# First layer norm of a macaron block: eight of twelve input pieces from GpSimd's DMA queue, transposes among the products

### What does this kernel compute?

```python
x = x + 0.5 * ffn(layernorm(x)); x = x + attn(layernorm(x)); x = x + 0.5 * ffn(layernorm(x))   # x: 2 x 4096 x 4096, f32

def ffn(x):
    probs = softmax(x @ W_router.T)                     # 8 experts
    p, idx = top_k(probs, 2); p = p / sum(p)
    combine = einsum('nk,nke->ne', p, onehot(idx, 8))
    h = einsum('nd,erd->ner', x, A)                     # rank 16 for each expert
    expert = einsum('ner,eor->no', h * combine[:, :, None], B) * 2.0
    return x @ W_base.T + b_base + expert

def attn(x):
    Q, K, V = x @ Wq.T, x @ Wk.T, x @ Wv.T               # 32 heads of 128 for Q, one for K and V
    Qr, Kr = rope(Q), rope(K)
    return sliding_window_sigmoid_attention(Qr, Kr, V, 512) @ Wo.T
```

### Which lines change?

Five small constants are loaded from ScalarE's queue instead of SyncE's. Pieces 0 to 3 of `x` stay on SyncE's queue, in buffers 4, 5 (the room of `xc[1]`), 1 and 2; pieces 4 to 11 are issued by GpSimd, piece 4 at the start (buffer 0), the others when the piece before them in their buffer is normalised, piece 11 into the staging buffers behind the cast of the experts' B. GpSimd also clears the two accumulators. Weight tile 2 is loaded before the low-rank weights. VectorE normalises ten pieces with one gating among them, then the last two. On TensorE the transposes of pieces 4 to 9 stand among the groups of products, and on ScalarE square roots, copies and casts are put in an order that fits. The lines that only declare semaphore names are left out here.

```diff
@@ -176,7 +176,9 @@
     usm = [att.f32(8) for _ in range(2)]
 
     x2v = XCR[2].again().f32(8192)
-    xbuf = [KVR.again().f32(4096), x2v[:, 0:4096], x2v[:, 4096:8192], SGR.again().f32(4096)]
+    x1v = XCR[1].again().f32(8192)
+    xbuf = [KVR.again().f32(4096), x2v[:, 0:4096], x2v[:, 4096:8192], SGR.again().f32(4096),
+            x1v[:, 0:4096], x1v[:, 4096:8192]]
     up0 = XCR[0].again().f32(8192)
     x2s = [up0[:, 4096 + k * 1024:4096 + (k + 1) * 1024] for k in range(4)]
     x2s += [x2v[:, k * 1024:(k + 1) * 1024] for k in range(8)]
@@ -210,7 +213,7 @@
 
 
     TK, TV, TQ, TO, TF = 32, 33, 34, 66, 98
-    halves = [(0, 0), (0, 1), (1, 0), (1, 1), ("wa", 0), ("wa", 1), (2, 0), (2, 1), ("bs", 0), ("bs", 1)]
+    halves = [(0, 0), (0, 1), (1, 0), (1, 1), (2, 0), (2, 1), ("wa", 0), ("wa", 1), ("bs", 0), ("bs", 1)]
     halves += [(k, hf) for k in range(3, TO + 7) for hf in range(2)] + [("wa2", 0), ("wa2", 1)]
     halves += [(TO + 7, 0), (TO + 7, 1), ("bs2", 0), ("bs2", 1)]
     halves += [(k, hf) for k in range(TO + 8, TF + 32) for hf in range(2)]
@@ -283,7 +286,7 @@
         tile_last[TQ + h] = ("mq", 2 * h + 1)
 
 
-    xslot = [0, 1, 2, 0, 1, 2, 0, 1, 2, 0, 3, 0]
+    xslot = [4, 5, 1, 2, 0, 1, 2, 0, 1, 2, 0, 3]
 
 
     x1_seq = [(t, c) for t in (2, 0, 1) for c in range(0, NC, 2)]
@@ -338,18 +341,12 @@
 
 
     def sync(sy):
-        sy.dma_start(out=eyef, in_=eye_h).then_inc(*up("cst", 0, 16))
-        sy.dma_start(out=bh, in_=bb_h).then_inc(*up("cst", 1, 16))
-        sy.dma_start(out=vmf, in_=vm_h).then_inc(*up("cst", 2, 16))
-        sy.dma_start(out=a01, in_=a01_h).then_inc(*up("cst", 3, 16))
-        sy.dma_start(out=rst, in_=wr_h).then_inc(*up("cst", 4, 16))
-
         def half(*key):
             m = HALF[key]
             if m >= 2:
                 sy.wait_ge(*at("cast", m - 2))
             if m in (10, 11):
-                sy.wait_ge(*at("normed", 10))
+                sy.wait_ge(*at("normed", 11))
             sy.dma_start(out=stg[m % 2], in_=half_src(key)).then_inc(*up("stg%d" % (m % 2), m, 16))
 
         def tile(k):
@@ -358,11 +355,6 @@
 
         def piece(i):
             k = xslot[i]
-            if i == 10:
-                sy.wait_ge(*at("cast", HALF[("bs", 1)]))
-            earlier = [j for j in range(i) if xslot[j] == k]
-            if earlier:
-                sy.wait_ge(*at("normed", earlier[-1]))
             sy.dma_start(out=xbuf[k][:, 0:2048], in_=xp_h[i][:, 0:2048]).then_inc(*up("xa%d" % k, i, 16))
             sy.dma_start(out=xbuf[k][:, 2048:4096], in_=xp_h[i][:, 2048:4096]).then_inc(*up("xb%d" % k, i, 16))
 
@@ -412,23 +404,17 @@
             piece(i)
         tile(0)
         tile(1)
+        tile(2)
         half("wa", 0)
         half("wa", 1)
-        tile(2)
-        for i in range(4, 8):
-            piece(i)
         half("bs", 0)
         half("bs", 1)
         for n in range(4):
             residual(n)
-        for i in range(8, 12):
-            piece(i)
-            if i > 8:
-                residual(i - 5)
-        for n in range(7, 10):
+        for n in range(4, 7):
             residual(n)
         tile(3)
-        for n in range(10, 13):
+        for n in range(7, 13):
             residual(n)
         tile(4)
         tile(5)
@@ -584,8 +570,19 @@
 
 
     def gpsimd(q):
+        for i in range(4, 12):
+            k = xslot[i]
+            earlier = [j for j in range(i) if xslot[j] == k]
+            if earlier:
+                q.wait_ge(*at("normed", earlier[-1]))
+            if i == 11:
+                q.wait_ge(*at("cast", HALF[("bs", 1)]))
+            q.dma_start(out=xbuf[k][:, 0:2048], in_=xp_h[i][:, 0:2048]).then_inc(*up("ya%d" % k, i, 16))
+            q.dma_start(out=xbuf[k][:, 2048:4096], in_=xp_h[i][:, 2048:4096]).then_inc(*up("yb%d" % k, i, 16))
+            if i == 4:
+                q.memset(f1["acc1"], 0.0)
+                q.memset(f1["acc2"], 0.0).then_inc(*up("acczero", "f1"))
         q.wait_ge(*at("acczero", "f1"))
-        q.drain()
 
         last_sum = {}
 
@@ -769,35 +766,55 @@
             a.activation(f["acc1"][:, tk(t)], bank(mb), ACT.Copy)
             a.activation(f["acc2"][:, tk(t)], bank(mb), ACT.Square).then_inc(*up("meanback", (stage, t)))
 
-        for i in range(3):
-            deviation(i)
-            turned(i)
+        a.dma_start(out=eyef, in_=eye_h).then_inc(*up("cst", 0, 16))
+        a.dma_start(out=bh, in_=bb_h).then_inc(*up("cst", 1, 16))
+        a.dma_start(out=vmf, in_=vm_h).then_inc(*up("cst", 2, 16))
+        a.dma_start(out=a01, in_=a01_h).then_inc(*up("cst", 3, 16))
+        a.dma_start(out=rst, in_=wr_h).then_inc(*up("cst", 4, 16))
+        deviation(0)
+        turned(0)
+        deviation(1)
+        turned(1)
         cast(0, 0)
+        deviation(2)
+        turned(2)
+        cast(0, 1)
         deviation(3)
+        cast(1, 0)
         turned(3)
-        cast(0, 1)
-        tile(1)
+        cast(1, 1)
+        deviation(4)
+        cast(2, 0)
+        deviation(5)
+        turned(4)
+        cast(2, 1)
         a.wait_ge(*at("cst", 4))
         a.activation(f1["ar"][:, :, 128:136], resh(rst, (NC, 8)), ACT.Copy)
+        deviation(6)
+        turned(5)
         cast("wa", 0)
         cast("wa", 1)
-        tile(2)
-        gate("f1", 0)
-        hwcopy("f1", 0)
-        for i in range(4, 8):
-            deviation(i)
-            turned(i)
+        deviation(7)
+        turned(6)
         cast("bs", 0)
         cast("bs", 1)
+        deviation(8)
+        turned(7)
+        gate("f1", 0)
+        deviation(9)
+        hwcopy("f1", 0)
         for of in range(3):
             sq("f1", of, 0)
-        deviation(8)
         gate("f1", 1)
         hwcopy("f1", 1)
+        deviation(10)
+        a.wait_ge(*at("normed", 9))
+        turned(8)
+        deviation(11)
+        turned(9)
         for of in range(3):
-            deviation(9 + of)
-            turned(8 + of)
             sq("f1", of, 1)
+        turned(10)
         turned(11)
         tile(3)
         gate("f1", 2)
@@ -935,8 +952,6 @@
         v.tensor_copy(vmb, vmf)
         v.drain()
         v.tensor_scalar(bh, bh, 0.5, None, ALU.mult)
-        v.memset(f1["acc1"], 0.0)
-        v.memset(f1["acc2"], 0.0).then_inc(*up("acczero", "f1"))
 
         def normalise(i):
 
@@ -944,9 +959,9 @@
             x = xbuf[k]
             for g in range(8):
                 if g == 0:
-                    v.wait_ge(*at("xa%d" % k, i))
+                    v.wait_ge(*at(("xa%d" if i < 4 else "ya%d") % k, i))
                 if g == 4:
-                    v.wait_ge(*at("xb%d" % k, i))
+                    v.wait_ge(*at(("xb%d" if i < 4 else "yb%d") % k, i))
                 v.bn_stats(stats[j][:, g, :], x[:, g * 512:(g + 1) * 512])
             v.drain()
             v.bn_aggr(meanvar[j], stats[j]).then_inc(*up("moments", i))
@@ -1022,17 +1037,16 @@
             v.wait_ge(*at("meanback", (stage, t)))
             v.tensor_tensor(a2, bank(sb), a2, ALU.subtract).then_inc(*up("varback", (stage, t)))
 
-        for i in range(4):
+        for i in range(10):
             normalise(i)
-        gating("f1", 0)
-        for i in range(4, 8):
-            normalise(i)
+            if i == 8:
+                gating("f1", 0)
         for of in range(3):
             evac("f1", of, 0)
-        normalise(8)
         gating("f1", 1)
+        normalise(10)
+        normalise(11)
         for of in range(3):
-            normalise(9 + of)
             evac("f1", of, 1)
         gating("f1", 2)
         for of in range(3):
@@ -1337,24 +1351,28 @@
             turn(i)
         pe.wait_ge(*at("turned", (3, 3)))
         products(("f1", 0, 0), xc[0], 0)
+        turn(4)
         products(("f1", 1, 0), xc[0], 1)
+        turn(5)
+        products(("f1", 2, 0), xc[0], 2)
+        turn(6)
         lowranks(0)
-        products(("f1", 2, 0), xc[0], 2)
+        turn(7)
+        pe.wait_ge(*at("turned", (7, 3)))
+        products(("f1", 0, 1), xc[1], 0)
         gtrans("f1", 0)
-        for i in range(4, 8):
-            turn(i)
-        lowranks(1)
         pe.wait_ge(*at("cast", HALF[("bs", 1)]))
         for of in range(3):
             bias(("f1", of, 0))
-        products(("f1", 0, 1), xc[1], 0)
+        lowranks(1)
+        products(("f1", 1, 1), xc[1], 1)
         gtrans("f1", 1)
-        bias(("f1", 0, 1))
         turn(8)
-        for of in (1, 2):
-            products(("f1", of, 1), xc[1], of)
+        products(("f1", 2, 1), xc[1], 2)
+        turn(9)
+        for of in range(3):
             bias(("f1", of, 1))
-            turn(8 + of)
+        turn(10)
         turn(11)
         lowranks(2)
         products(("f1", 0, 2), xc[2], 0)
```

More of the change, by code:

```diff
@@ L193, in program @@
              "c2v", "c2p"]
-    NAMES += ["stg%d" % k for k in range(2)] + ["xa%d" % k for k in range(4)] + ["xb%d" % k for k in range(4)]
+    NAMES += ["stg%d" % k for k in range(2)] + ["xa%d" % k for k in range(6)] + ["xb%d" % k for k in range(6)]
```

(1 more changed line is left out.)

### What did one profiled run look like?

One profiled execution on the slowest core, in us unless ns is written; L12 is line 12 of the kernel. 1 busy time (PEld: TensorE's weight loads), 2 busy tenths in 40 slices (PEclk: granted clock), 3 DMA queues, 4 the chain that ended last, 5 costly groups with the idle time before them and its releaser, 6 DMA issues.

```text
span 2604.4 us, 38955 instructions; the slowest of 8 cores (2585.8 to 2604.4 us)
## 1 busy us (share of the span) xinstructions
PE 2402.8 (92%) x12994; PEld 1166.3 (45%) x12994; DVE 986.5 (38%) x2581; ACT 946.4 (36%) x1066; POOL 613.6 (24%) x602
## 2 busy tenths in 40 slices
PE   3568999999999569999999999999999898999999
PEld 2444444444444224455445454444444344444444
DVE  5561111111113348888888888401010052222222
ACT  3432322222222215555555555443333232322221
POOL 0021544444442211111111111344444221000000
PEclk8789999999999779999999999999999999999999
DMA  6943655555575853333333333577777885766763
GB/s 213 291 139 117 224 174 173 176 174 171 170 238 172 264 162 98 98 98 99 103 101 103 100 98 98 186 270 254 227 232 232 265 287 165 248 225 212 227 222 111
DMA packets 115762, 469.90 MB, mean 180 GB/s; under 512 B 13680, under 2 KB 13936, under 8 KB 78192
## 3 DMA queue, kind: packets, MB, share of 16 engines
q1 hardware_dynamic: 97648, 408.69, 51.0%
q0 software_dynamic: 17920, 58.73, 5.7%
HBM read 408.65 MB, written 58.72 MB: 179 GB/s over the span
## 4 chain that ended last, share of the span: by engine, by line
PE 59%; DVE 16%; DVEq 9%; DMA 6%; issue 6%; ACT 2%; SPq 1%; POOL 0%; ACTq 0%; POOLq 0%
PE PS L1302 54%; DVEq L1153 5%; DVE arena L1156 3%; DVE arena L1162 3%; DVEq L1161 2%; DVE arena L1084 2%; DVE arena L1154 2%; DVE arena L1158 2%; PE PS L1274 1%; PE PS L1314 1%; DMA arena<-wo 1%; DMA arena<-wb 1%; DMA arena<-x1h 1%; ACT arena L722 1%; ACT arena L706 1%
## 5 line engine op out<-in xcount | busy, mean ns | idle before, releaser
L1302 PE MATMUL PS<-arena 128*128 128x512 bf16 x7104 | 1571.6, 381 | 10.8 <-DVE arena L1018 2.8
L1302 PEld LDWEIGHTS PS<-arena 128*128 128x128 bf16 x7104 | 696.6, 98 | 854.8 <-issue 26.3
L706 ACT ACTIVATE arena<-arena 128x2048 bf16<-128x2048 f32 (+1 forms) x268 | 449.1, 1697 | 495.3 <-PE PS L1302 232.4
L1465 PE MATMUL PS<-arena 128*128 128x512 bf16 x2048 | 555.9, 380 | 0.0
L858 ACT ACTIVATE arena<-PS 128x512 bf16<-128x512 f32 x384 | 228.9, 597 | 298.2 <-PE PS L1484 294.7
L749 ACT ACTIVATE arena<-arena 128x512 f32<-128x512 f32 x145 | 90.5, 628 | 601.9 <-DVE arena L1012 400.6
L1012 DVE SCALAR_TENSOR_TENSOR arena<-PS,arena 128x512 f32<-128x512 f32 x96 | 71.9, 750 | 554.5 <-PE PS L1314 547.1
L1465 PEld LDWEIGHTS PS<-arena 128*128 128x128 bf16 x2048 | 187.9, 98 | 141.6 <-issue 2.8
L650 POOL TENSOR_TENSOR arena<-arena 128x512 bf16<-128x512 f32 x64 | 80.9, 1264 | 611.4 <-DVE arena L1086 611.4
L606 POOL TENSOR_TENSOR arena<-arena 128x512 f32<-128x512 f32 x145 | 184.2, 1270 | 56.6 <-ACT arena L749 56.5
L1010 DVE TENSOR_TENSOR arena<-PS,arena 128x512 f32<-128x512 f32 x64 | 44.2, 691 | 384.4 <-PE PS L1302 368.9
(11 more groups left out here) (118 smaller groups left out, 1351.0 us busy)
## 6 DMA issues: line engine op xcount, KB each, us to landing
arena<-wb SPq DMA_DIRECT2D x128, 1024.0 KB, 7.9
arena<-wq SPq DMA_DIRECT2D x64, 1024.0 KB, 6.3
arena<-wo SPq DMA_DIRECT2D x64, 1024.0 KB, 7.3
arena<-xp SPq DMA_DIRECT2D x24, 1024.0 KB, 12.4
arena<-xr SPq DMA_DIRECT2D x96, 256.0 KB, 2.8
x1h<-arena POOLq DMA_DIRECT2D x96, 256.0 KB, 3.6
arena<-x1h SPq DMA_DIRECT2D x48, 512.0 KB, 8.9
arena<-x1h SPq DMA_DIRECT2D x64, 256.0 KB, 2.9
```

The costliest lines, as they stand in the source:

```text
L706: a.activation(dst[:, 16 - n:16, :], src[:, 16 - n:16, :], ACT.Copy).then_inc(*up("cast", m))
L1302: mm = pe.matmul(b, w[:, c, :], xct[:, c, :], start=(c == 0), stop=(stop and c == NC - 1))
L1465: mm = pe.matmul(bank(u % 2), w[:, c, :], xc[hf][:, c, :], start=(c == 0), stop=(c == NC - 1))
```

### How fast was the old version?

| | |
|---|---|
| median of three runs | 2599.16 us (2597.71 to 2645.56) |
| profiled execution, its own time | 2605.93 us |
| its span on the slowest core (core 1) | 2604.4 us |
| spans of the eight cores | 2585.8 to 2604.4 us |
| granted TensorE clock, mean of a core | 0.968 to 0.974 |
| busy: TensorE / VectorE / ScalarE / GpSimd | 92% / 38% / 36% / 24% |
| HBM read / written | 408.65 MB / 58.72 MB |
| `x` pieces: 24 halves of 1024 KB, median from issue to landing | 12.4 us |

### What happened to the run time?

The kernel now needs 0.94% more time.

The changed kernel takes 2624.68 us (median; before 2598.43 us). The ratio of the executions compared is 1.0094, with a 95% interval of 1.0076 to 1.0112: slower by about 0.9%, where 0.9% faster was forecast. Executions in which a whole die keeps a lower clock to the end (one of the four here) are left out of this and of every later ratio and count, but not of the medians in microseconds.

A forecast was written before the change was run, and what follows sets the result against it. In the first layer norm TensorE was not the limit, about 55 us idle, waiting on VectorE's normalising and gating. Piece, group and stage times put the last gating 23 us earlier, kept whole to the end: 2576 us, range 2560 to 2597 us.

The forecast's parts named there:

- Behind the stage nothing changes, so the gain reaches the end whole.: After the first layer norm's stage: work unchanged, so the 23 us gained there shorten the whole time by as much.
- The first four pieces are not helped, and piece 4 competes with them.: Start of the first layer norm: pieces 0 to 3 gain nothing; piece 4 shares their DMA engines; no size given.
- Piece 11 at about 160, and the last gating at about 190.: First layer norm's end: last piece at about 160 us, last gating at about 190 us, 23 us earlier.
- The pace of the pieces: VectorE, first layer norm: some 9.5 us a piece; twelve with one gating need until about 136 us, 186 us before.
- the second gating: First layer norm: reached at about 137 us, counting product groups, transposes and low-rank stages; the last two square roots follow it.
- The last gating's wait: First layer norm's end: the 8 us wait stays, since its gate still stands behind the casts of tile 3.
- The rival: First layer norm: shared transfers and ScalarE's in-order copies stall VectorE, first piece 8 us later, 2607 us; no separate chance given.

### Why was the prediction wrong?

**The main cause.** The change was measured 0.94% slower because it brings TensorE a stretch of about 160 us at a granted clock of 0.81 on some pairs of cores, among them the slowest. In the profile, cores 0, 1, 6 and 7 have it from about 170 to 330 us; core 6 does 380 matmuls from 220 to 320 us where core 5, at 1.00, does 465. At the end of the first layer norm's stage these two are 4 us apart, at the end of the first feed-forward 23 us. As far as these runs show, the stretch hangs on one place in ScalarE's new order: the square root of piece 10 stands ahead of the copies of piece 8's transposes, so TensorE stands idle for 6.46 us at 154.5 us. With these copies moved ahead and nothing else changed, no core of the profile had 0.81, no pair of cores in nine executions had a lower clock, and the ratio to before fell from 1.0094 to 1.0010 (0.9999 to 1.0021). With the constants also back on SyncE's queue, the same move took the ratio from 1.0062 to 0.9972 (0.9958 to 0.9986).

**"Behind the stage nothing changes, so the gain reaches the end whole."** This is the step that failed by most. The work behind the stage was unchanged, but its clock wasn't: 8.40 us for a group of products instead of 6.91 us until 329 us. The forecast took the clock of the old schedule for granted and had no term for it.

**"The first four pieces are not helped, and piece 4 competes with them."** Named, but given no price in the sum, and the move of the constants was not priced at all. VectorE's first statistics came at 30.7 us instead of 10.4 us on core 6. About 7 us of this are piece 4's: with the loads from GpSimd alone they came at 17.3 to 18.1 us. The rest is the constants' queue: 128 KB took 26.2 us to land instead of 3.3 us. In the kernel before, this move alone cost 0.45% (0.16 to 0.74%), about 12 us; taking it back gained 0.32% from the changed kernel (not clear of noise) and 0.38% once the stall was gone, some 8 to 10 us. So even without the 0.81 the change would not have been faster.

**"Piece 11 at about 160, and the last gating at about 190."** The pace of the pieces was right: the last was normalised at 163 to 166 us once the constants were back, and at 175 to 179 us in the changed kernel with its late start (177 to 182 us before, where the forecast has 186). Behind it the sum was short. With the constants back, the bias behind the last gating stood at 198.5 to 201.1 us on cores at full clock, some 10 us later than forecast. On one of these cores the second gating ran from 134 to 141 us, as forecast, so the late first piece had cost nothing up to there; the last piece was normalised 5 us late, and a wait for ScalarE's copies of piece 10, which stand behind its squares and so behind GpSimd's additions, was not in the sum (6.70 us there; 6.61 us ahead of the transposes at 182.7 us in the changed kernel). The last gating's wait stayed, as forecast (7.27 us). Against the stage's end of 208.5 to 213.1 us before, that is a gain of 10 to 12 us, not 23.

**The rival.** The forecast's way to a slower time, the first piece 8 us later and 2607 us, had the right mechanism at the start. It held that each piece keeps its old distance, which it didn't: from the first piece's statistics to the last's it took 139 us instead of 162 us on core 6, and from 90 to 100 us TensorE was busy for 8.87 us instead of 1.98. And it too did not know of the clock.

**The sum as measured.** About -0.3% from orders and loads (the kernel with constants on SyncE and the stall gone), about +0.4% from the constants' queue (1.0010 with them on ScalarE's), and about +0.8% with the stall, nearly all of it the clock at 0.81: together +0.9%. These are steps from one kernel to the next, so they add up by construction.

**What stays open.** Why 0.81 begins there. All eight cores of the changed kernel's profile have the stall (6.45 to 6.49 us), the fall to half clock and the return, and four of them then keep 1.00. The new orders with every piece on SyncE's queue had the same stall (6.48 us), the same fall and return, and no 0.81 in the profile. The loads from GpSimd with the old orders had a pair at a lower clock in five of ten executions. So the stall isn't sufficient, what else must come together wasn't settled, and that it is needed rests on two kernels without it. These two, and the new orders on SyncE's queue, were timed later than the changed kernel and than the kernel with the constants back, which were not timed again beside them; in the kernel before, two of 21 executions had such a pair at the earlier time and none of 20 at the later. That the chip had become less prone to 0.81 in between is unlikely as the whole reason (13 of 13 executions with such a pair, then 0 of 18 with the copies moved), but these runs do not exclude it.

### What carries over to other kernels?

Look at the granted clock of each core before explaining a difference in time: a stretch in which TensorE is "busy" all the time can be a fifth slower, and the count of matmuls in a window shows it. In an in-order engine that both feeds VectorE and empties PSUM, put the copies that free a bank ahead of the instruction that waits for another engine; here one such place was worth 0.8%, nearly all of it through the clock: the stage itself ended only some 3 us earlier. And small constants that everything waits for belong ahead of large transfers on the same queue: moving them to a queue of their own, beside 8 to 10 MB of other loads, delayed the first work by 13 to 16 us.

### What did the runs show of the hardware that was not expected?

There is a third granted clock beside half and full: 0.812. It came on neighbouring pairs of cores (0 and 1, 6 and 7 in one profile; 4 to 7 in another) within some 2 us of each other by each core's own start, and ended 159 to 161 us later on all eight of them (at 329 to 330 us in one profile, at 317 to 320 us in the other), while TensorE was busy. All eight cores ran products without a gap at 1.00 for over 600 us in the kernel before. The Trainium skill ("TensorE: Matmul & The Clock Gate", section "Part 1: The HAM clock gate") tells of a peak-current limiter that takes a whole die to 13/16 of the clock and holds it while the load lasts. The level agrees (0.8125). The rest does not agree with these stretches: in the first profile pairs had it while the other pair of their die kept 1.00 (in the second, both pairs of one die had it), and in both it ended under full load. Where the two differ, the measurement decides here; no run shows what releases it.
